# A scan-and-experts kernel: the fourth power, the opening statistics, the copies of u and the products of the output weights change place

## The diff under test

TensorE makes the fourth doubling of the powers (`powers_of(3, 8)`) between the turns of blocks 0 and 1, where two filler matmul pairs stood, not after the sums of block 0; ScalarE's copies of it go ahead of its work for block 1. On VectorE the statistics of blocks 2 to 12 and what follows from them stand earlier by a few instructions, `low1(0)` behind the statistics of blocks 2 and 3. GpSimd copies u of blocks 0, 1 and 2 into `hu`, which VectorE did. The products of `output_weights` go from behind block 12 to the first three rounds of the chunk scan, in place of that scan's filler matmuls; the fourth round's filler is dropped. ScalarE's copies of them go behind block 15, and TensorE's wait for `w_ext_l` goes from ahead of stage B to its block 2.

```diff
--- before.py
+++ after.py
@@ -273,6 +273,7 @@
         block = ctx.enter_context(nc.Block(no_gpsimd_drain=True))
         QI = L // 4
         LATE = 6
+        EARLY_U = 3
         XG = [slice(0, 2), slice(2, 4), slice(4, 8), slice(8, 12), slice(12, 16)]
         SG = XG[:3] + [slice(8, 16)]
         EXP_COUNT = 3
@@ -373,6 +374,10 @@
             pool.wait_ge(s_split, 2)
             pool.tensor_tensor(w_mix_l[:], w_mix_s[:], w_mix_h[:].bitcast(F32), ALU.subtract).then_inc(s_split, 1)
             pool.tensor_tensor(w_gate_l[:], w_gate_s[:], w_gate_h[:].bitcast(F32), ALU.subtract).then_inc(s_split, 1)
+            for i in range(EARLY_U):
+                pool.wait_ge(s_us, i + 1)
+                pool.tensor_copy(hu[S:2 * S, i, :], mix[S:2 * S, i % 2, :]).then_inc(s_hu, 1)
+                pool.wait_ge(s_hu, i + 1)
             pool.wait_ge(s_wl, NWL)
 
             def first_weights(k):
@@ -615,20 +620,25 @@
                 router_a(i)
 
             high1(0, 0, False)
+            powers_of(3, 8)
+            high1(1, 1, False)
+            std1(1)
             act.wait_ge(s_wa, 3 * 16)
             gate_a(0, 0, False)
-            high1(1, 1, False)
-            std1(1)
             router_a(0)
-            powers_of(3, 8)
             high1(2, 0, True)
             gate_a(1, 1, False)
             sigmoid_a(0, 0, ACT.Identity)
             sigmoid_a(1, 1, ACT.Identity)
             router_a(1)
+            gate_a(2, 0, True)
+            high1(3, 1, True)
             std1(2)
+            sigmoid_a(2, 0, ACT.Identity)
+            router_a(2)
             for i in range(2, L - 3):
-                block_a(i, i % 2, True, kind=ACT.Identity if i < LATE else ACT.Sigmoid)
+                if i > 2:
+                    block_a(i, i % 2, True, kind=ACT.Identity if i < LATE else ACT.Sigmoid)
                 if i < 4:
                     chunk_half(i - 2)
                 if 4 <= i < 10:
@@ -642,12 +652,12 @@
                     act.activation(router_mean[:], YROUTE[:, 0:NE], ACT.Copy, scale=1.0 / D).then_inc(s_rm, 1)
             block_a(L - 3, 1, True)
             late_sigmoid(LATE - 1)
+            block_a(L - 2, 0, True)
+            block_a(L - 1, 1, True, more=False)
             act.wait_ge(s_yc, 2)
             act.copy(w_ext[:, :, D:D + NE], YROUTE[:, 0:KC * NE].rearrange("p (m e) -> p m e", e=NE))
             act.copy(sums_r[:], YROUTE[:, KC * NE:(KC + 1) * NE])
             act.copy(ycat[:], YCAT).then_inc(s_ycs, 1)
-            block_a(L - 2, 0, True)
-            block_a(L - 1, 1, True, more=False)
 
 
             def block_b(i, par, upto=4 * L):
@@ -873,13 +883,12 @@
                           start=(m == 0), stop=(m == L // 2 - 1)).then_inc(s_c, 1)
 
             turn_a(0, 0, False)
-            keep_busy(2)
+            powers_of(3, 8)
             turn_a(1, 1, False)
             pe.wait_ge(s_split, 4)
             products_a(0, 0, 0)
             pe.wait_ge(s_const, 9)
             sums_a(0, 0)
-            powers_of(3, 8)
             turn_a(2, 0, True)
             products_a(1, 1, 1)
             pe.wait_ge(s_pcp, 4)
@@ -891,19 +900,20 @@
                     last = pe.matmul(YROUTE[:, 0:NE], ones[:], w_mix_s[:, k, 0:NE], start=(k == 0), stop=(k == KC - 1))
                 last.then_inc(s_yc, 1)
 
-            def output_weights():
-
-                pe.wait_ge(s_wl, NWL)
-                pe.wait_ge(s_bm, 1)
-                pe.wait_ge(s_rcw, 1)
-                one(YCAT, ab_t_s[:], cd_t_s[:])
+            def output_weights(n):
+
+                if n == 0:
+                    one(YCAT, ab_t_s[:], cd_t_s[:])
+                    return
                 stationary = [[w_out_t_s[:, k, m * P:(m + 1) * P] for k in range(KC)] for m in range(KC)]
                 stationary += [[b_out_m[:, k, :] for k in range(KC)]]
-                for n, lhs in enumerate(stationary):
-                    for k in range(KC):
-                        last = pe.matmul(YROUTE[:, n * NE:(n + 1) * NE], lhs[k], router_c[:, k, :],
-                                         start=(k == 0), stop=(k == KC - 1))
-                last.then_inc(s_yc, 1)
+                for c, lhs in enumerate(stationary):
+                    if (c < 2) == (n == 1):
+                        for k in range(KC):
+                            last = pe.matmul(YROUTE[:, c * NE:(c + 1) * NE], lhs[k], router_c[:, k, :],
+                                             start=(k == 0), stop=(k == KC - 1))
+                if n == 2:
+                    last.then_inc(s_yc, 1)
 
             for i in range(2, L):
                 if i < L - 1:
@@ -919,8 +929,6 @@
                 if i == 10:
                     pe.wait_ge(s_pcp, 12)
                     router_sums()
-                if i == 12:
-                    output_weights()
             chunk_pair(L // 2 - 1)
 
             for r in range(4):
@@ -933,8 +941,11 @@
                                          carry[:, r % 2, b, 0:NJ - far], start=(k == 1), stop=(k == terms[-1]))
                     last.then_inc(s_cmm, 1)
                 if r == 0:
-                    pe.wait_ge(s_rx, L)
-                one(bank[5][:, 0:BC], w_gate_h[:, 0, 0:P], w_gate_h[:, 0, :])
+                    pe.wait_ge(s_wl, NWL)
+                    pe.wait_ge(s_bm, 1)
+                    pe.wait_ge(s_rcw, 1)
+                if r < 3:
+                    output_weights(r)
 
 
             def block_b(i, par, upto=4 * L):
@@ -949,6 +960,8 @@
                     one(bank[2][0:S, 0:BC], step_w[:],
                         hu[:, bass.ds(i, 1), :].rearrange("p o c -> p (o c)")).then_inc(s_h, 1)
                 if live(2, L + 2):
+                    if upto == 2:
+                        pe.wait_ge(s_wx, 2)
                     pe.wait_ge(s_ygl, i - 1)
                     if upto >= 3:
                         pe.wait_ge(s_x1, i - 2)
@@ -969,7 +982,6 @@
                     last.then_inc(s_y, 1)
 
             pe.wait_ge(s_ycs, 1)
-            pe.wait_ge(s_wx, 2)
             for i in range(4):
                 block_b(i, i % 2, i)
             with pe.Fori(1, L // 4 - 1) as q:
@@ -1123,28 +1135,37 @@
 
             norm1(0, 0, False)
             norm1(1, 1, False)
-            low1(0, 0)
             dve.wait_ge(s_x[1], 16 * NB)
             statistics(2)
             statistics(3)
+            low1(0, 0)
             spread(1)
             dve.wait_ge(s_x[2], 16 * NB)
             statistics(4)
-            statistics(5)
             inverse(1)
             for i in range(1, 8):
                 norm1(i + 1, (i + 1) % 2, True)
                 low1(i, i % 2)
-                place_u(i - 1, (i - 1) % 2)
-                if i in (2, 4):
-                    dve.wait_ge(s_x[2 + i // 2], 16 * NB)
-                if i <= 5:
+                if i == 4:
+                    dve.wait_ge(s_hu, EARLY_U)
+                    dve.wait_ge(s_x[4], 16 * NB)
+                if i > EARLY_U:
+                    place_u(i - 1, (i - 1) % 2)
+                if i == 2:
+                    statistics(7)
+                    spread(2)
+                    dve.wait_ge(s_x[3], 16 * NB)
+                    statistics(8)
+                    inverse(2)
+                elif i < 5:
+                    statistics(2 * i + 3)
                     statistics(2 * i + 4)
-                    statistics(2 * i + 5)
-                if i in (1, 5):
-                    spread(2 + i // 4)
-                if i in (2, 6):
-                    inverse(2 + i // 4)
+                elif i == 5:
+                    for n in range(13, L):
+                        statistics(n)
+                    spread(3)
+                elif i == 6:
+                    inverse(3)
             for k in range(KC):
                 last = dve.tensor_scalar(b_out_m[:, k, :], ones[:], bias_s[:, 1 + KC + k:2 + KC + k], None, ALU.mult)
             last.then_inc(s_bm, 1)
```

## The computation

```python
# x: (2, 2048, 256); state 64; 8 experts, hidden 1024; everything float32
def mixer(x, W_in, b_in, W_gate, b_gate, W_out, b_out, A, Bm, C, D):
    u = x @ W_in + b_in
    gate = sigmoid(x @ W_gate + b_gate)
    def step(h, u_t):
        h = h @ A + u_t @ Bm
        return h, h
    hs = scan(step, zeros, u over t)
    y = (hs @ C.T + u @ D.T) * gate
    return y @ W_out + b_out

def experts(x, router_w, fc, proj):
    e = argmax(softmax(x @ router_w.T))            # one expert for each token
    return square(relu(x @ fc[e])) @ proj[e].T

x = x + mixer(layernorm(x), ...)
return x + experts(layernorm(x), ...)
```

## Where the time went without the edit

| | before |
|---|---|
| median of 3 runs | 407.42 us |
| lowest, highest | 404.97, 407.71 us |
| profiled execution | 405.86 us, span 404.2 us |
| mean granted TensorE clock | 0.991 |
| PE busy | 389.4 us (96%) |
| VectorE (DVE) busy | 257.9 us (64%) |
| ScalarE (ACT) busy | 221.9 us (55%) |
| GpSimd (POOL) busy | 231.1 us (57%) |
| chain that ended last | PE 88%, DVE 6%, issue 2%, ACT, POOL and DMA 1% each |

### One profiled run, no edit

One profiled execution on the slowest core, in us unless ns is written; L12 is line 12 of the kernel. 1 busy time (PEld: TensorE's weight loads), 2 busy tenths in 40 slices (PEclk: granted clock), 3 DMA queues, 4 the chain that ended last, 5 costly groups with the idle time before them and its releaser, 6 DMA issues.

```text
span 404.2 us, 8896 instructions
## 1 busy us (share of the span) xinstructions
PE 389.4 (96%) x2921; PEld 357.3 (88%) x2921; DVE 257.9 (64%) x553; ACT 221.9 (55%) x442; POOL 231.1 (57%) x244
## 2 busy tenths in 40 slices
PE   6999999999998899999999999999999999999994
PEld 4778898667777578999999999999999999999994
DVE  3999552347778782675665676665677566567662
ACT  2567776144442253757555658555655755565541
POOL 4186444168744053586863686964773686368444
PEclk9999999999999998999999999999999999999998
DMA  7940000000222801152441152341161144110221
GB/s 236 357 187 2 0 2 2 0 2 2 108 108 109 316 2 33 40 205 87 132 170 42 32 211 63 131 170 53 37 232 55 31 131 166 44 32 21 56 53 40
DMA packets 13766, 37.38 MB, mean 92 GB/s; under 512 B 2604, under 2 KB 8111, under 8 KB 11696
## 3 DMA queue, kind: packets, MB, share of 16 engines
q1 hardware_dynamic: 9312, 26.81, 18.5%
q0 software_dynamic: 4064, 10.20, 8.9%
q10 hardware_dynamic: 368, 0.08, 0.1%
HBM read 28.53 MB, written 9.60 MB: 94 GB/s over the span
## 4 chain that ended last, share of the span: by engine, by line
PE 88%; DVE 6%; issue 2%; ACT 1%; POOL 1%; DMA 1%; SPq 0%; POOLq 0%; DVEq 0%
PE bank L780 24%; PE bank L781 23%; PE bank L782 23%; PE bank L785 9%; PE bank L1025 2%; PE bank L832 2%; DVE stats L1080 1%; PE bank L932 1%; DMA rows<-x_in_dram 1%; PE bank L872 1%; PE bank L1016 1%; PE bank L863 1%; POOL xt_l L422 1%; DVE wh L1303 1%; DVE xt_l L1114 0%
## 5 line engine op out<-in xcount | busy, mean ns | idle before, releaser
L780 PE MATMUL bank<-wh,hid_l 128*128 128x256 f32 x320 | 92.2, 288 | 0.0
L780 PE MATMUL bank<-xe_h,wl 128*128 128x256 f32 x320 | 90.8, 284 | 0.2 <-DVE xe_l L1362 0.2
L782 PE MATMUL bank<-xe_h,wh 128*128 128x256 f32 x320 | 90.5, 283 | 0.0
L781 PE MATMUL bank<-xe_l,wh 128*128 128x256 f32 x320 | 90.5, 283 | 0.0
L782 PE MATMUL bank<-wh,hid_h 128*128 128x256 f32 x320 | 90.5, 283 | 0.0
L781 PE MATMUL bank<-wl,hid_h 128*128 128x256 f32 x320 | 90.5, 283 | 0.0
L721 ACT ACTIVATE gate<-bank 128x512 f32<-128x512 f32 x80 | 47.7, 596 | 69.7 <-PE bank L782 69.7
L1329 DVE SCALAR_TENSOR_TENSOR bank<-bank,gate 128x512 f32<-128x512 f32 x80 | 55.9, 699 | 34.7 <-ACT gate L721 34.3
L388 POOL TENSOR_TENSOR wl<-wraw,wh 128x1024 fp32r<-128x1024 f32 x28 | 67.1, 2419 | 0.2
L780 PEld LDWEIGHTS bank<-xe_h,wl 128*128 128x128 f32 x320 | 61.4, 192 | 0.8 <-DVE xe_l L1362 0.7
L781 PEld LDWEIGHTS bank<-xe_l,wh 128*128 128x128 f32 x320 | 61.4, 192 | 0.0
(11 more groups left out here) (191 smaller groups left out, 724.3 us busy)
## 6 DMA issues: line engine op xcount, KB each, us to landing
wraw<-fc_dram SPq DMA_DIRECT2D x8, 1024.0 KB, 4.8
wraw<-proj_dram SPq DMA_DIRECT2D x8, 1024.0 KB
x_rows<-rows SPq DMA_DIRECT2D x4, 1064.0 KB, 4.1
rows<-x_in_dram SPq DMA_DIRECT2D x6, 512.0 KB, 8.2
rows<-x_in_dram SPq DMA_DIRECT2D x4, 256.0 KB, 4.2
fetched<-x_rows,id_in POOLq DMA_INDIRECT x42
out_dram<-gate,id_out POOLq DMA_INDIRECT x40
place_s<-place_dram SPq DMA_DIRECT2D x1, 264.0 KB, 5.8
```

The costliest lines, as they stand in the source:

```text
L780: pe.matmul(dst, lhs[1], rhs[0], start=start, stop=False)
L781: pe.matmul(dst, lhs[0], rhs[1], start=False, stop=False)
L782: return pe.matmul(dst, lhs[0], rhs[0], start=False, stop=stop)
```

## Expected

The prediction took TensorE to bound the kernel where the change acts, busy from 20 to 60 us. Opening 0.6 plus scan 0.9 minus 0.2 made 1.3 us won: 406.1 us, between 404.0 and 407.7 us.

## Measured

The edit cost 0.75% of the run time.

| | before | after |
|---|---|---|
| median | 407.11 us (5 runs) | 409.46 us (5 runs) |
| lowest, highest | 404.97, 407.71 us | 408.93, 409.65 us |
| ratio | | 1.0075, 95% interval 1.005 to 1.010 |
| profiled execution, span | 405.86 us, 404.2 us | 408.93 us, 407.2 us |

What follows compares the result with a forecast made beforehand.

Steps and rivals of the forecast that it cites:

- The changed opening: Opening up to block 3: delays from the early fourth power and waits removed balance to 0.6 us won.
- The output weights' products in the scan: Scan: 1.80 us of products leave block 12 and replace 0.93 us of fillers, 0.9 us won, less 0.2 us given back.
- began stage B 1.5 us earlier: Start of stage B after the scan: it could begin 1.5 us earlier, before 0.2 us is given back.
- a wait of 0.43 us for the normalised block 3: Opening: TensorE's 0.43 us wait goes, with statistics and the first copies of u off VectorE's way.
- its way to the other side: Fourth power wholly at the slow rate, its copies delay the statistics' root, output weights' split a microsecond later: 408.3 us.
- The fourth power: Opening: moved from 14.06 us to about 10 us, it costs more than its 1.07 us.
- the first products 0.9 us later: Opening: the first products start some 0.9 us later, while 1.2 us between block 0's sums and block 2's turn go.
- The 0.2 us for GpSimd's late split: Stage B: the later split and router passes end at about 79.6 us, delaying GpSimd's low half of block 0, 0.2 us lost.

## Afterwards

### Why the prediction was wrong

The forecast was 1.3 us faster; the change is 2.4 us slower by the first medians (407.11 to 409.46 us) and 0.71% slower in 12 more runs on another chip. Both halves of it missed. The changed opening (fourth power, statistics and copies of u) was to win 0.6 us, and alone on the kernel before it lost 1.9 us in the mean. The output weights' products in the scan were to win 0.7 us net, and alone they lost 0.9 us.

**The main cause is the granted clock, which the forecast took to be constant.** The forecast won 0.9 us by moving the products into the scan and began stage B 1.5 us earlier, all at full clock. In the trace TensorE's clock stands at 0.50 (1.2 GHz) at 80 to 85 us, where the products of stage B are the path: from stage B's first matmul to its first output product 6.4 us pass, 4.5 us before, so 2.0 us go there. In 12 runs of the changed kernel and 23 of the kernel before, made on one chip, the mean span grew by 2.96 us (404.70 to 407.66) and the mean granted clock fell from 0.9923 to 0.9864. At the 2.4 us of span that go with 0.01 of clock among executions of one kernel, 1.4 us of the 2.96 us are the clock, by estimate and within 0.8 us either way; if all lost clock were lost time it would be 2.4 us. The root's place, told below, is 0.9 us of them, and some 0.6 us remain. The opening has the larger share of the loss, but in pieces: the root, the longer drop at 150 us that its trace shows, and the rest.

What TensorE did before the clock fell: matmuls of 64 rows and 64 columns of weights, with products only 8 columns wide between them in place of 256-column fillers, for 5 to 8 us from the scan's first matmul on. All six traces of kernels with all the products in the scan show the drop between 75 and 87 us, and none of the five others. With the scan's part alone on the old opening the drop is there too and costs 2.0 us at the start of stage B; the time is that of before within its interval (1.0018, 0.9982 to 1.0054), as the moved work wins 0.4 us and its trace has no drop at 150 us. With only the 8-column products taken out of the scan again, 6 of 12 executions had a mean clock of 0.994 or above, as 44 of 88 of the kernel before, against 4 of 53 with them in it. Keeping the fillers beside the narrow products didn't hold the clock. That the drop comes with the scan's products is thus shown, and that the narrow ones bring it is shown for most executions; why 3 of 12 runs were still at 0.980 without them stays open. The Trainium skill, in "TensorE: Matmul & The Clock Gate", section "What's actually happening", says that "the default state is throttled, and activity releases the throttle". Here the throttle came back while TensorE counted as busy for 4.64 of the 5 us from 75 to 80 us, so the trace doesn't bear the sentence out if activity is read as the profile's busy time.

**Second cause: one square root's place.** The forecast said that with statistics moved up, a wait of 0.43 us for the normalised block 3 would go and 0.6 us be won by block 3. That wait did go. But the step looked only at that wait and not at the next one. The root for blocks 4 to 7 (0.31 us) came to stand behind ScalarE's work on block 2, which waits for that block's products, and VectorE's new list asks for the root sooner after the aggregation that feeds it: one piece of work stands between them, five did before. VectorE, busy for 24.0 of the 25 us from 15 to 40 us before the change and so nearly as tight as TensorE, stood idle for 1.56 us, and the normalisation that followed fell beside GpSimd's bias adds and took 1.55 us in place of 0.73 us. With the root alone put back the whole change had a mean span of 406.72 us and not 407.66 us, at the same mean clock: 0.9 us. These means scatter by more, but from the turn of block 2 to the sums of block 15 the traces differ by 0.97 us. It then still is 0.34% slower than before, 2.0 us in the mean, of which the clock is 1.5 us by the estimate. The 0.6 us that the opening was to win never showed: with the early root the opening alone takes 0.4 us more than before, the same within its interval (1.0010, 0.9992 to 1.0027).

The forecast named as its way to the other side that ScalarE's copies of the fourth power hold up the statistics' root. That happened, to the earlier root for blocks 2 and 3: VectorE waited 0.81 us for it. It cost nothing, as block 2 was normalised from 14.59 us on (14.52 us before) and TensorE turned it only at 17.52 us.

**The fourth power: it isn't the cause.** The forecast had it cost more early on, and it took 2.0 us at the slow early rate, against 1.07 us later. The forecast had the first products 0.9 us later; they came 1.65 us later, and what it left out is that the slow rate then went on under all of block 0's products: 0.21 us a matmul to 17.2 us, 0.12 us from 11.7 us on before. With the fourth power alone moved, the rate stayed slow to 14.4 us, yet the turn of block 4 came no later (22.96 us; 23.19 before) and the time was the same (1.0003, 0.998 to 1.0026). That the slow rate ended at 17.2 us in one profiled run and at 14.4 to 16.3 us in the others with the whole opening changed is a scatter that no run here explains; it makes 1.4 us between two traces of the same changed kernel at the turn of block 4 (24.90 and 23.52 us).

**Output weights in the scan.** The forecast took 1.80 us out behind block 12 and replaced 0.93 us of fillers, so that the scan would grow by 0.87 us. It grew by 1.41 us: in the scan the three pieces hold TensorE for 2.21 us, not 1.80, which with the fillers gone makes 1.27 us, and the last round and the wait behind it take 0.14 us more, at half clock. So the move wins 0.4 us at most, not 0.9; the scan alone has 0.5 us once its clock is taken out by the estimate. The forecast's picture of the scan was right: each round is full, and fillers and products alike lie on the path. The 0.2 us for GpSimd's late split was a step that didn't occur in the changed kernel: GpSimd's second router pass ended at 83.04 us, 3.4 us later than reckoned, but its low half of block 0 then waited 1.57 us for ScalarE, as TensorE at half clock was later still.

**What the late part gave back.** 1.3 us come back from stage B to the end, where the kernel before has its own clock drop, at 150 to 155 us during routing (0.66), and the changed kernel has none there. Nor is that the change's doing as such: the second trace of the changed kernel has a drop there too (0.96 at 150 to 155 us, 0.70 at 155 to 160 us). A single profile of each would have credited it to the change; the means over runs hold all such drops.

### What to carry to other kernels

Where a matmul is only a filler it may still hold up the clock for what follows: before putting real but narrow products in its place, price the stretch behind at half rate too (here 2.0 us against 0.4 us won). When the instructions of one engine are moved, read every engine's list for the small instruction that hands over between them: a 0.31 us root behind the wrong wait cost 0.9 us, because the engine that waited for it had no slack. And when a kernel's granted clock differs from run to run, compare means of span and clock over a dozen runs, not one trace, and take the price of the clock from how the span follows it within one kernel (here 2.4 us for 0.01, not the 4.0 us of lost clock).

### What the hardware showed that was not expected

- The rate of TensorE in the first 11 to 17 us is half of the later one (0.21 and 0.12 us from start to start for 256 columns), while the granted clock reads 1.00.
- Products of 8 columns take 0.12 to 0.15 us a pass in the scan (0.10 to 0.11 us behind block 12), about as long as 256 columns in fp32r (0.12 us from start to start), and the clock fell to 0.50 behind them though PE counts as busy over 90%.
- VectorE's normalisation of two 128x256 tiles took 0.73 us alone and up to 1.57 us beside GpSimd's adds, and a VectorE copy of 16 columns 0.15 us alone and 1.06 us beside GpSimd's 1.30 us subtraction. The Trainium skill, in "SBUF — State Buffer", section "SBUF: two separate sides", says that VectorE and GpSimd share a port pair by an exclusive lock, which a GpSimd instruction or a VectorE instruction of certain kinds holds to its end; the 1.06 us copy, which ended 0.02 us after the subtraction, agrees.
